# Separate task orders for each engine in an attention and mixture-of-experts kernel

## What was changed

Every task now says, for each engine that it needs, how long that takes and which earlier parts it waits for (`needs`). `schedule` plays the laid-out list through with these numbers and gives each engine its own order: always the task that can start first, and among those within 0.3 us of it the one that comes first in the list. Within one kind of task the order stays. The banks are taken in the order in which TensorE then fills them. Some waits name more than they did, since one task no longer implies another. In the layout the choices of the halves (2, 1) and (3, 0) are set at two tasks to a slot, and their scatters, like those of each first half, at two to a slot. The second fill of the slots, the spare rows and the second sum is issued behind the first sequence's key copies, and no longer behind the load of the second sequence's x.

```diff
     def route(self, half, first):
         b, x = half
         tasks = self.route_tasks(b, x)
-        after = self.chain(tasks, first, [(("scale", b, x, PR - 1, QT - 1), 1)])
-        for q in range(QT):
-            for k in range(TOPK):
-                self.put(("scat", b, x, q, k), self.at[tasks[-1]] + 1 + q * TOPK + k, after, 2)
+        if half < (B - 2, 1):
+            self.chain(tasks, first, [(("scale", b, x, PR - 1, QT - 1), 1)])
+            first = self.at[tasks[-1]] + 1
+        else:
+
+            for n, t in enumerate(tasks):
+                self.slots.setdefault(first + n // 2, []).append(t)
+            first += len(tasks) // 2
+
+        first = max(first, self.last_scatter)
+        pace = 1.0 if half < (B - 2, 1) and x else 0.5
+        for n in range(QT * TOPK):
+            self.last_scatter = first + int(pace * n)
+            self.slots.setdefault(self.last_scatter, []).append(("scat", b, x, n // TOPK, n % TOPK))
...
+    def needs(self, t):
...
+        elif kind in ("max", "max_ctx"):
+            b, x = t[1:3]
+            keys = range(QT * t[5], QT * t[5] + QT) if kind == "max" else (TPB,)
+            yield "pe", 0.45 if kind == "max" else 0.6, [("k_turn", b, j, "act") for j in keys] + [
+                ("q_turn", b, QT * x + j, "act") for j in range(QT)]
+            n = self.block_no[(b, x, t[3] if kind == "max" else t[3] // 2)]
+            yield "dve", 1.38 if kind == "max" else 0.48, [(*t, "pe")] + (
+                [("neg", *self.blocks[n - 1], "dve")] if n else [])
...
+        elif kind == "scat":
+            b, x, q, k = t[1:]
+            q0, q1 = self.part_of[(b, x, q)]
+            yield "pool", 1.29, [("slot_ids", b, x, q0, q1, "dve"), ("scale_weights", b, x, q0, q1, "dve"),
+                                 ("hn", b, x, q, "act")]
+        elif kind == "scores":
+            n = self.step_no[t[1:]]
+            b, x, pr, kt = t[1:]
+            done = []
+            if n:
+                done.append(("scores", *self.steps[n - 1], "act", -1.06))
+            if n >= 2:
+                done.append(("scores", *self.steps[n - 2], "act"))
+            if kt == 0:
+                done.append(("qb", b, x, pr, "act"))
+                if x == 0:
+                    done.append(("kv_done", b, "sp", 4.5) if pr == 0 or not b else ("o_copy", b - 1, 1, 1, "sp", 4.5))
+            yield "pe", 0.93, done
+            done = [(*t, "pe", -0.46)]
+            if n >= NPR:
+                done.append(("values", *self.steps[n - NPR], "pe"))
+            yield "act", 1.2, done
+        elif kind == "values":
+            b, x, pr, kt = t[1:]
+            done = [("scores", *t[1:], "act", -0.6)]
+            n = self.block_no[t[1:4]]
+            if kt == 0 and n:
+                done.append(("o_copy", *self.blocks[n - 1], "act"))
+            yield "pe", 1.75, done
+        elif kind == "o_copy":
+            n = self.block_no[t[1:]]
+            done = [("values", *t[1:], NKT - 1, "pe")]
+            if n:
+                done += [("scale", *self.blocks[n - 1], q, "dve") for q in range(QT)]
+                if t[3] == 0:
+                    done.append(("proj", *self.blocks[n - 1][:2], QT - 1, "pe"))
+            yield "act", 2.4, done
+            if t[2:] == (1, 1) or t[1:] == (B - 1, 0, PR - 1):
+                yield "sp", 0.3, [("values", *t[1:], NKT - 1, "pe")]
+        elif kind == "scale":
+            yield "dve", 1.33, [("o_copy", *t[1:4], "act")]
+
...
+    def schedule(self):
...
+        queues = {e: {} for e in ENGINES}
+        for n, t in enumerate(tasks):
+            parts = list(self.needs(t))
+            for e, time, done in parts:
+                if e == "pe" and t[0] in UNITS:
+
+                    done = done + [(*k, -time) for other, _, need in parts if other == UNITS[t[0]][1] for k in need
+                                   if k != (*t, "pe") and type(k[-1]) is str]
+                queues[e].setdefault(t[0], []).append((n, t, time, done))
+        for e in ENGINES:
+            for k in queues[e].values():
+                k.reverse()
+
+        end, free = {("stats", 0, STATS_PIECES - 1, "dve"): 16.5}, dict.fromkeys(ENGINES, 0.0)
+        self.order = {e: [] for e in ENGINES}
+        banks = [None] * SIDE
+        filled = 0
+        self.units = []
+
+        def ready(e, n, t, time, done):
+            at = free[e]
+            for k in done:
+                late = 0.06
+                if type(k[-1]) is float:
+                    k, late = k[:-1], k[-1]
+                if k not in end:
+                    return None
+                at = max(at, end[k] + late)
+            if e == "pe" and t[0] in UNITS:
+                for i in range(UNITS[t[0]][0]):
+                    last = banks[(filled + i) % SIDE]
+                    if last:
+                        if last not in end:
+                            return None
+                        at = max(at, end[last] + 0.06)
+            return at
+
+        best = {}
+        while any(queues[e] for e in ENGINES):
+            for e in ENGINES:
+                if e in best:
+                    continue
+                can = [(ready(e, *k[-1]), k[-1]) for k in queues[e].values()]
+                can = [k for k in can if k[0] is not None]
+                if can:
+                    soon = min(k[0] for k in can)
+                    best[e] = min((k for k in can if k[0] <= soon + PATIENCE), key=lambda k: k[1][0])
+            e = min(best, key=lambda k: best[k][0])
+            at, (n, t, time, done) = best[e]
+            queues[e][t[0]].pop()
+            if not queues[e][t[0]]:
+                del queues[e][t[0]]
+            free[e] = end[(*t, e)] = at + time
+            self.order[e].append(t)
+            if e == "pe" and t[0] in UNITS:
+                count, by = UNITS[t[0]]
+                for i in range(count):
+                    banks[filled % SIDE] = (*t, by)
+                    filled += 1
+                self.units += [t] if count == 1 else [(*t, i) for i in range(count)]
+            best = {}
+        self.end = end
...
-    emptied = []
-    for i, u in enumerate(units):
-        emptied.append(sum(owner(w) == owner(u) for w in units[:i + 1]))
+        return "vec" if UNITS[u[0]][1] == "dve" else "act"
+
+
+    emptied = [0] * len(units)
+    for e in ("act", "dve"):
+        n = 0
+        for t in plan.order[e]:
+            if t[0] in UNITS and UNITS[t[0]][1] == e:
+                for u in [t] if UNITS[t[0]][0] == 1 else [(*t, i) for i in range(2)]:
+                    n += 1
+                    emptied[unit_no[u]] = n
...
-            for t in plan.tasks:
+            for t in plan.order["sp"]:
...
                         copy_kb(0, 1)
+                        fill_slots(1)
+                        sp.dma_start(out[NTOK:NTOK + DUMP, :].rearrange("(p t) d -> p t d", t=2),
+                                     rows[1][:, 0:2, 0:D]).then_inc(s["filled"], 16)
+                        sp.dma_start(odd_sum.rearrange("(p t) d -> p t d", p=P),
+                                     rows[1][:, 0:1, 0:D].to_broadcast([P, (NTOK + DUMP) // P, D])
+                                     ).then_inc(s["filled"], 16)
...
-                    if b == 1:
-                        fill_slots(1)
-                        sp.dma_start(out[NTOK:NTOK + DUMP, :].rearrange("(p t) d -> p t d", t=2),
-                                     rows[1][:, 0:2, 0:D]).then_inc(s["filled"], 16)
-                        sp.dma_start(odd_sum.rearrange("(p t) d -> p t d", p=P),
-                                     rows[1][:, 0:1, 0:D].to_broadcast([P, (NTOK + DUMP) // P, D])
-                                     ).then_inc(s["filled"], 16)
...
-            for t in plan.tasks:
+            for t in plan.order["pe"]:
...
-                    if (x, pr) == (0, 0):
+                    if tile == 0:
                         wait_empty(pe, ("k_turn", b, QT * half + QT - 1))
-                        wait_empty(pe, ("q_turn", b, QT - 1))
+                        wait_empty(pe, ("q_turn", b, QT * x + QT - 1))
...
-                    if (x, h) == (0, 0):
+                    if h % 2 == 0:
                         wait_empty(pe, ("k_turn", b, TPB))
+                        wait_empty(pe, ("q_turn", b, QT * x + QT - 1))
...
+                        c, before = (b, pair - 1) if pair else (b - 1, KEY_PAIRS - 2)
+                        wait_full(act, ("q_turn", c, key_order(c)[2 * before + 1]))
...
-                                       ("max_ctx", b, x, 2 * pr + 1)), key=unit_no.get))
+                                       ("max_ctx", b, x, 2 * pr + 1)), key=lambda u: emptied[unit_no[u]]))
```

More of the change, by code:

```diff
@@ L79 @@
           "count", "pos", "slots", "slot_ids", "weights", "scale_weights")
+CHOICE_TIME = {"gates": 0.9, "group_sums": 2.2, "groups": 0.85, "group_ids": 0.9, "mask_groups": 2.6, "bar_groups": 0.9,
+               "best": 0.75, "replace": 1.2, "chosen": 0.85, "count": 0.9, "pos": 0.9, "slots": 1.4, "slot_ids": 0.4,
```

(178 more changed lines are left out.)

## The computation

```python
x = x + xattn(ctx, _layernorm(x), mask, ...)
    # xn, ln = layernorm(ctx), layernorm(latents)
    # q = ln @ Wq.T;  k, v = halves of concat([xn @ Wkv.T, ln @ Wlkv.T])
    # qn, kn = rmsnorm(q, qn_g) * SCALE, rmsnorm(k, kn_g), by head
    # out = softmax(where(mask, qn @ kn.T, -max)) @ v @ Wo.T + bo
x = x + ffn(_layernorm(x), gate_w, gate_bias, w_gate, w_up, w_down)
    # scores = sigmoid(x @ gate_w.T); 4 best of 8 groups; 8 best experts; weights scaled to 2.5
    # pos = number of earlier rows of the same expert; valid = pos < 256
    # y = (silu(buf @ w_gate) * (buf @ w_up)) @ w_down, buf = the rows of each expert
    # out[token] += y * weight
```

## Where the time went without the edit

| | before |
|---|---|
| median of three runs | 1217.79 us |
| the profiled execution's own time | 1225.86 us |
| its span in the trace | 1224.0 us |
| TensorE matmuls busy | 963.0 us, 79% |
| VectorE busy | 633.4 us, 52% |
| ScalarE busy | 460.1 us, 38% |
| GpSimd busy | 589.1 us, 48% |
| 256 scatters to `slot_rows` on GpSimd | 252.4 us, 986 ns each |
| mean granted clock of TensorE | 0.901 |

### Its profile

How to read it: one execution, slowest core, us unless ns; L and a number is a source line. 1 busy time by engine, 2 the same in 40 slices (tenths; PEclk the granted TensorE clock), 3 DMA queues, 4 the chain that set the end, 5 groups by cost and what they waited for, 6 DMA issues and landing times.

```text
span 1224.0 us, 13037 instructions
## 1 busy us (share of the span) xinstructions
PE 963.0 (79%) x3736; PEld 598.8 (49%) x3736; DVE 633.4 (52%) x2026; ACT 460.1 (38%) x930; POOL 589.1 (48%) x531
## 2 busy tenths in 40 slices
PE   3669999997999989999998999973029977778800
PEld 1344555553555544555554544542028866666600
DVE  3355546657578858658755765457504422222300
ACT  2552566623565444475552334431013322222200
POOL 3340022304273447273546354356736667767783
PEclk9887999998999999999998989996559989998955
DMA  8309600122110133110021712106029987878668
GB/s 312 125 5 352 233 1 1 35 55 81 53 70 33 61 120 127 50 64 23 33 70 52 262 37 97 43 12 248 9 88 281 274 197 138 141 137 141 87 69 149
DMA packets 79286, 133.67 MB, mean 109 GB/s; under 512 B 13419, under 2 KB 48027, under 8 KB 79217
## 3 DMA queue, kind: packets, MB, share of 16 engines
q1 hardware_dynamic: 47345, 91.04, 22.7%
q0 software_dynamic: 31872, 41.80, 17.6%
HBM read 60.76 MB, written 93.00 MB: 126 GB/s over the span
## 4 chain that ended last, share of the span: by engine, by line
PE 46%; DVE 20%; issue 10%; DMA 10%; POOL 9%; ACT 4%; POOLq 0%; DVEq 0%; ACTq 0%; SPq 0%
PE ps_o L869 17%; PE ps_u L786 7%; DMA out_rows<-again,row_ids 6%; DVE mp L1182 5%; PE ps_s L853 4%; POOL out_rows L735 4%; PE ps_s L855 4%; PE ps_u L809 3%; DMA odd_sum<-again,row_ids 3%; POOL odd_sum L735 3%; PE ps_u L797 2%; PE ps_u L878 2%; DVE den L1198 2%; POOL slot_rows L668 1%; PE ps_u L824 1%
## 5 line engine op out<-in xcount | busy, mean ns | idle before, releaser
L668 POOL DMA_INDIRECT slot_rows<-rows,slot_idx x256 | 252.4, 986 | 168.3 <-issue 159.2
L1182 DVE TENSOR_REDUCE mp<-ps_u 128x1 f32<-128x512 f32 x256 | 164.3, 684 | 143.4 <-PE ps_u L809 142.0
L1057 ACT ACTIVATE probs<-ps_s 128x512 f32<-128x512 f32 x256 | 139.1, 595 | 210.6 <-PE ps_s L855 209.8
L869 PE MATMUL ps_o<-probs,V 128*128 128x512 f32 (+1 forms) x288 | 145.5, 630 | 5.7 <-ACT den L1074 5.7
L869 PE MATMUL ps_o<-probs,pool 128*128 128x512 f32 (+1 forms) x288 | 145.3, 629 | 4.1 <-ACT den L1074 4.1
L683 POOL TENSOR_TENSOR pool<-pool,rs_y 128x1024 f32<-128x1024 f32 (+1 forms) x20 | 32.9, 1644 | 211.1 <-DVEq L1177 211.1
L1332 DVE TENSOR_SCALAR again<-ps_o,again 128x256 f32<-128x256 f32 x128 | 56.0, 479 | 142.6 <-DMA out_rows<-again,row_ids 83.8
L930 PE MATMUL ps_u<-again 128*128 128x256 f32 x512 | 126.8, 392 | 0.0
L735 POOL DMA_INDIRECT out_rows<-again,row_ids x64 | 99.3, 1551 | 55.9 <-DVE row_ids L1333 20.4
L735 POOL DMA_INDIRECT odd_sum<-again,row_ids x64 | 99.2, 1551 | 37.9 <-issue 17.8
L855 PE MATMUL ps_s<-qbT,Kb 65*128 65x512 f32 (+1 forms) x288 | 116.5, 405 | 0.0
(11 more groups left out here) (185 smaller groups left out, 1464.1 us busy)
## 6 DMA issues: line engine op xcount, KB each, us to landing
again<-in_wexp SPq DMA_DIRECT2D x64, 384.0 KB, 6.7
slot_rows<-rows SPq DMA_DIRECT2D x2, 10272.0 KB, 33.8
again<-slot_rows SPq DMA_DIRECT2D x64, 321.0 KB, 4.3
Kb<-K SPq DMA_DIRECT2D x16, 275.5 KB, 4.0
odd_sum<-rows SPq DMA_DIRECT2D x1, 4352.0 KB, 22.8
pool<-in_x SPq DMA_DIRECT2D x4, 1024.0 KB, 8.4
xres<-in_x SPq DMA_DIRECT2D x8, 512.0 KB, 3.6
out_rows<-xres SPq DMA_DIRECT2D x8, 512.0 KB, 2.8
```

What stands on the lines that cost most here:

```text
L668: pool.indirect_dma_start(out=slot_rows, out_offset=bass.IndirectOffsetOnAxis(ap=slot_idx[x][:, q, k:k + 1], axis=0), in_=rows[x][:, q, :] ...
L869: i = pe.matmul(ps_o[:, hh, :], V[b % 2][0:rk, pr, kt, DH * hh:DH * hh + P], probs[0:rk, n % NPR, hh, :], start=(kt == 0), stop=(kt == NKT ...
L1057: act.activation(probs[:, n % NPR, hh, :], ps_s[:, u % NSC, :], ACT.Exp).then_inc(s["probs_made"], 1)
L1182: v.tensor_reduce(mp[:, i, tile, half:half + 1], bank((*t, i))[:, :], AX.X, ALU.max).then_inc(s["emptied_vec"], 1)
```

## On the chip

Faster: a run takes 2.5% less time than it did.

The changed kernel takes 1190.79 us (median of 10 runs, 1178.87 to 1195.34), against 1220.16 us for the kernel before in the same comparison (1216.97 to 1226.19). The ratio is 0.9745, with a 95% interval of 0.971 to 0.978: 2.5% faster.

What follows compares the result with a forecast made beforehand. TensorE was taken to set the pace in the attention, so only its idle time there and the tail could be won: 1217.8 - 20 - 5 - 10 = 1183 us, stated as 1184, range 1162 to 1207 us.

Steps and rivals of the forecast that it cites:

- TensorE sets the pace, and half of its idle time in the middle can be won: Attention, 160 to 820 us: TensorE busy 617.72 of 660 us; own orders win 20 of its 42 idle us.
- The maxima wait for a bank and the counting matmul for the choice: Attention's middle: 14.3 us of waits for VectorE to empty a bank and 8.1 us for its expert choice come from the common order.
- The front gives 5 us: From 20 to 160 us: engines work in a chain that a new order shortens little; 5 of 26 idle us won.
- The tail gives 10 us: Between attention and experts: choice and scatters at twice the pace let the last scatters end at about 894, not 903.57 us.
- The way to a slower kernel: One more 2.5 us wait in each of 16 blocks costs 40 us, ending about 1223 us; slower by over 0.5%: chance 0.09.
- the experts' part: The experts, after the tail: this part stays as it is, with no gain.

## Afterwards

### Why the prediction was right, and where it was not

The main cause: each engine now has an order of its own. With the own orders and the old layout of choices and scatters, and the second fill at its new place, the kernel took 1169.6 us against 1219.5 before, and with the very course of the change joined again to one list for all engines it took 1235.4 us against the change's 1190.8. With the layout and the fill's place changed alone it took 1248.9 us. The new layout takes a part back: 21 us, the difference of 1190.8 and 1169.6.

**TensorE sets the pace, and half of its idle time in the middle can be won: right, a little small.** The prediction took 20 of 42 us. The blocks became 25.9 us shorter. TensorE's idle time in them fell by 12.5 us; its busy time fell by 13.4 us, about 1 of it from the clock by the 51.7 and 49.7 us of work at the lower level. Where the rest lies is open. The page gives the same values matmuls 611 and 613 ns each instead of 629 and 630, but one group of score matmuls 523 ns instead of 498; waits too short to show as idle would fit, and no run isolates them. One execution also weighs little here: in the kernel without 16 of the scatters, whose course is the same until 7 us before the last values, the blocks were 10 us shorter, with 23.4 us at the lower level.

**The maxima wait for a bank and the counting matmul for the choice: right.** These waits fell from 14.3 to 2.3 us and from 8.1 to 0.4 us.

**The front gives 5 us: right.** The first scores came 7.1 us earlier. TensorE's waits for ScalarE's normalised rows fell from 22.7 us in seven to 17.1 in one, and all its idle time ahead of the first scores from 42.6 to 34.3 us; the first sequence's keys were done sooner, and their copies issued at 79.6 and not at 90.0 us. A load moved much further, but nothing ahead of the first scores waits for it: the second sequence's x was issued at 52.5 us and not at 94.1, since SyncE no longer holds it behind the key copies. With the fill put back behind this load, the load was issued at 53.0 us and the first scores still came only at 102.6 us. The Trainium skill, page "Trainium Architecture — The Big Picture", section "Inside one NeuronCore", says that every engine has its own instruction stream and that they meet only in semaphores. The trace agrees: before the change the last rows of the first x were normalised at 76.5 us, and from there to 94.1 us only its place in the list held the load.

**The tail gives 10 us: this step failed.** The reasoning was that GpSimd is behind with the half before the last, and that laying out this half's choice and scatters at twice the pace lets the last ones start at once. The first part was right: without 16 of those scatters the tail fell from 80.3 to 69.3 us. The second was wrong: the tail went from 80.4 to 80.3 us, because the half's first scatter still started 7 us ahead of the last values, as before (7.4 and 7.1 us). The reasoning left out what the own orders do to this distance. They bring the last values forward by more than the choice on VectorE: with the own orders and the old layout the last values ended 56.0 us earlier than before the change and the half's first scatter started 47.3 us earlier, 1.3 us behind them, and the tail grew to 85.5 us. The doubled choices only made this good, for with the choices alone put back as they were the tail was 85.6 us. Why they win no more is in part argued: a denser layout moves a task's place and not its inputs, and in the trace VectorE stood 6.7 us for the logits ahead of this choice.

**What the prediction did not price is what the layout costs the blocks.** Choices set two to a slot and scatters set earlier change which task the play-through prefers. From the ninth block's end on, TensorE was idle for 19.4 us instead of 6.7, with single waits of 5.4 and 3.8 us, and for 19.0 in that second execution of the same course; this part is the layout's. It also worked 29.6 us instead of 14.0 at the clock's lower level, but the second execution only 4.7, so that this part, some 8 us of time, is not shown to be the layout's. In these traces the blocks with the new layout were thus 22 us longer in one execution and 12 in the other (698.6 and 688.6 against 677.0 us). With only the choices put back the kernel took 1180.1 us, so choices and scatters seem to share the loss; that split is not settled.

**The way to a slower kernel: engines parked at a task taken early.** It was named as one more wait of 2.5 us in each block. Such waits came, but as a few large ones. It is also what sank the common lists: with only the layout and the fill's place changed, one wait of 27.0 us behind a load of x that was issued at 135.0 us made the kernel 29 us slower, and with the course joined to one list TensorE stood 19.2 us at one place in the front.

The sum, then, was close by luck in part. In the two profiled executions, of which that of the kernel before took 5.7 us more than its median, the kernel gained 35.5 us, as the sum of 35 us said, because the missing 10 us of the tail were made up by 6 more in the blocks and 2 each in the front and in the experts' part, whose matmuls the change leaves alone. The medians gained 29.4 us (1220.2 to 1190.8), and the measured time lies 7 us above the forecast of 1184 us.

### What to carry to other kernels

Where one program list feeds several in-order engines, look for waits in which an engine stands at a task while a later one on the same engine is ready; a separate order for each, played through with measured times, won 4% here, together with the fill's new place, without touching an instruction's work, and a list sorted for one engine lost it again. Test a new order and a new layout of its input apart: here one hid 21 us of the other. And before a difference of 10 us in one trace is given to an edit, look for the clock in a second trace of the same course. Before laying a tail's feeders out more densely, check that their inputs come earlier too.

### What the runs showed of the hardware

A short stall of TensorE can be paid twice. Stretches of 7 us of the changed kernel, around its wait of 3.8 us:

```profile
500.00:507.00 7.00, 2.73 (x10) 1.20 (x8) 6.61 (x9) 3.98 (x7) 6.83 (x9) 0.96 0.00 0
507.00:514.00 7.00, 6.71 (x19) 4.54 (x20) 6.36 (x10) 2.50 (x5) 2.70 (x2) 0.56 0.00 0
...
517.00:524.00 7.00, 6.96 (x30) 3.79 (x28) 3.17 (x5) 5.06 (x12) 2.65 (x3) 1.00 0.00 0
```

After a stretch with 2.73 us busy the granted clock fell to 0.56, nearly all at 1.2 GHz, and 19 matmuls filled a stretch of a length that held 30, of a somewhat other mix, at 2.4 GHz 10 us later. It need not be so. In the kernel without 16 of the scatters, whose course is the same up to there, the wait was 3.0 us and the clock stayed at 2.4 GHz; the second stretch held 33 matmuls:

```profile
500.00:507.00 7.00, 3.36 (x12) 1.38 (x10) 6.61 (x10) 4.61 (x8) 6.92 (x9) 1.00 0.00 0
507.00:514.00 7.00, 6.87 (x33) 4.43 (x33) 6.86 (x12) 4.24 (x10) 3.71 (x3) 1.00 0.00 0
```

The runs of the changed kernel go only roughly with the mean granted clock: the two shortest, 1178.9 and 1180.8 us, had 0.906 and the longest, 1195.3 us, 0.891, but one of 1188.5 us had 0.890. The kernel with the old layout stayed within 2.5 us, at 0.898 to 0.907.

Copies issued behind a large fill on the same queue wait for it: the four key copies took SyncE 18.09 us to issue instead of 3.13. The Trainium skill, page "DMA: Bandwidth & Descriptors", section "Queues, rings and completion order", says that each DMA engine takes the descriptors of a ring in their order. The trace agrees, with TensorE's 11.86 us of waiting ahead of the first scores.
